# First attention: placement of the small pieces between score groups, and another path for the spread queries

### What does this kernel compute?

```python
def attn_a(x, Wq, Wk, Wq2, Wk2, Wv, Wproj):        # x: layernormed, (32, 256, 128); 16 heads of 8
    q, k, q2, k2, v = (proj(Wq), proj(Wk), proj(Wq2), proj(Wk2), proj(Wv))
    q, k, q2, k2 = (rotary(a, cos, sin) for a in (q, k, q2, k2))
    scores = jnp.einsum('bqhd,bkhd->bhqk', q, k)
    scores2 = jnp.einsum('bqhd,bkhd->bhqk', q2, k2)
    pattern = where(causal, scores / Dh * (scores2 / Dh), 0.0)
    z = jnp.einsum('bhqk,bkhd->bhqd', pattern, v)
    return z.transpose(0, 2, 1, 3).reshape(Bx, Tx, C) @ Wproj.T
x = x + attn_a(layernorm(x), ...)
```

### What does the change do?

TensorE's small pieces are placed at other score groups: the values move from after group 3 to before group 2, the query transposes from before group 3 to before group 4, and turn_xn goes ahead of the key transposes. ScalarE no longer makes the four spread query tiles out of PSUM; it copies the transposed queries once into `q_whole`, and VectorE makes the four tiles from there, two after product 3 and two after product 4. The waits follow: the key transposes wait for the one copy, the wait on `x_added` moves from `values` to `turn_xn`, and `output` waits for the copied values.

```diff
@@ -237,6 +237,7 @@
         straight = sb("straight", [P, PER, 4 * H, DH])
         crossed = sb("crossed", [P, PER, 4 * H, DH])
         roped = sb("roped", [P, PER, 2, HALVES, P])
+        q_whole = sb("q_whole", [P, HALVES * T])
         q_t = [sb(f"q_t{i}", [P, HALVES, 4, T]) for i in range(2)]
         k_t = [sb(f"k_t{i}", [P, HALVES, T]) for i in range(2)]
         v = [sb(f"v{i}", [P, PER, QUADS * (4 * 32 + DH)]) for i in range(2)]
@@ -261,6 +262,7 @@
         terms_done = sem("aa_rotation_terms_done")
         roped_done = sem("aa_roped_done")
         turned = sem("aa_turned")
+        q_copied = sem("aa_queries_copied")
         q_spread = sem("aa_queries_spread")
         k_copied = sem("aa_keys_copied")
         first_done = sem("aa_first_scores_done")
@@ -357,11 +359,11 @@
                                        p_misc[:, T + t * P:T + (t + 1) * P].rearrange("p (q c e) -> p q c e", q=QUADS, e=DH),
                                        ACT.Identity).then_inc(v_copied, 1)
 
-                def spread_queries(g, par, pads):
+                def copy_queries(g):
                     act.wait_ge(turned, 2 * g + 1)
-                    for j in pads:
-                        act.activation(q_t[par][:, :, j, :], p_turn[:, :].rearrange("p (h q) -> p h q", h=HALVES), ACT.Identity,
-                                       scale=own[:, j:j + 1]).then_inc(q_spread, 1)
+                    if later(g):
+                        act.wait_ge(q_spread, 4 * g)
+                    act.activation(q_whole[:], p_turn[:, :], ACT.Identity).then_inc(q_copied, 1)
 
                 def copy_keys(g, par):
                     act.wait_ge(turned, 2 * g + 2)
@@ -387,7 +389,7 @@
                 normalise(1)
                 act.wait_ge(cleared, 2)
                 copy_v(0, 0)
-                spread_queries(0, 0, range(4))
+                copy_queries(0)
                 copy_xt(1)
                 copy_keys(0, 0)
                 normalise(2)
@@ -397,15 +399,14 @@
                     copy_first(g, 1)
                     if later(g):
                         copy_z(g - 1)
+                    if more:
+                        copy_v(g + 1, 1 - par)
                     copy_first(g, 2)
-                    if more:
-                        spread_queries(g + 1, 1 - par, (0, 1))
                     copy_first(g, 3)
                     if more:
-                        spread_queries(g + 1, 1 - par, (2, 3))
+                        copy_queries(g + 1)
                     copy_first(g, 4)
                     if more:
-                        copy_v(g + 1, 1 - par)
                         copy_keys(g + 1, 1 - par)
                     if more >= 2:
                         copy_xt(g + 2)
@@ -443,6 +444,12 @@
                         dve.tensor_tensor(patt[n % LAG][:, b, :, :].rearrange("p h q -> p (h q)"), p_second[(2 * n + b) % ROOMS][:],
                                           first[n % 2][:, b, :], ALU.mult).then_inc(patt_done, 1)
 
+                def spread_queries(g, par, heads):
+                    dve.wait_ge(q_copied, g + 1)
+                    for j in heads:
+                        dve.tensor_scalar(q_t[par][:, :, j, :], q_whole[:].rearrange("p (h q) -> p h q", h=HALVES), own[:, j:j + 1], None,
+                                          ALU.mult).then_inc(q_spread, 1)
+
                 def add_x(g):
                     dve.wait_ge(y_done, g + 1)
                     xs = k["x"][:, at(PER * g, PER), :]
@@ -455,6 +462,8 @@
 
                 rotate(0, 0)
                 rotate(0, 1)
+                dve.wait_ge(own_done, 1)
+                spread_queries(0, 0, range(4))
                 rotate(1, 0)
 
                 def turn(g, par, more):
@@ -466,7 +475,11 @@
                     if later(g):
                         add_x(g - 1)
                     product(g, 3)
+                    if more:
+                        spread_queries(g + 1, 1 - par, (0, 1))
                     product(g, 4)
+                    if more:
+                        spread_queries(g + 1, 1 - par, (2, 3))
                     product(g, 5)
                     if more >= 2:
                         rotate(g + 2, 0)
@@ -482,6 +495,8 @@
                     pe.wait_ge(xn_done, PER * g + PER)
                     if later(g):
                         pe.wait_ge(v_copied, PER * g)
+                    if not isinstance(g, int) or g > 2:
+                        pe.wait_ge(x_added, g - 2)
                     for t in range(PER):
                         mm = pe.transpose(p_misc[:, t * P:(t + 1) * P], xn[:, t, :], k["ident"][:])
                     mm.then_inc(xt_done, 1)
@@ -499,8 +514,6 @@
 
                 def values(g):
                     pe.wait_ge(xt_copied, g + 1)
-                    if not isinstance(g, int) or g > 1:
-                        pe.wait_ge(x_added, g - 1)
                     for t in range(PER):
                         for c in range(4):
                             mm = pe.matmul(p_misc[32 * c:32 * c + 32, T + t * P:T + (t + 1) * P],
@@ -510,7 +523,7 @@
                 def turn_side(g, side):
                     pe.wait_ge(roped_done, PER * g + PER)
                     if side:
-                        pe.wait_ge(q_spread, 4 * g + 4)
+                        pe.wait_ge(q_copied, g + 1)
                     for half in range(HALVES):
                         for t in range(PER):
                             at_col = (half * PER + t) * P
@@ -557,7 +570,7 @@
                 def output(g):
                     pe.wait_ge(z_copied, g + 1)
 
-                    pe.wait_ge(xt_copied, min(g + 3, B) if isinstance(g, int) else g + 3)
+                    pe.wait_ge(v_copied, PER * min(g + 3, B) if isinstance(g, int) else PER * g + 3 * PER)
                     for t in range(PER):
                         for c in range(4):
                             mm = pe.matmul(p_misc[32 * c:32 * c + 32, t * P:(t + 1) * P], z_t[:, t * P + 32 * c:t * P + 32 * c + 32],
@@ -582,22 +595,22 @@
                     scores(g, par, 1)
                     if later(g):
                         z(g - 1, 1 - par, 5)
+                    if more:
+                        values(g + 1)
                     scores(g, par, 2)
                     if later(g):
                         output(g - 1)
                     z(g, par, 0)
-                    if more:
-                        turn_side(g + 1, 0)
                     scores(g, par, 3)
                     z(g, par, 1)
                     if more:
-                        values(g + 1)
+                        turn_side(g + 1, 0)
                     scores(g, par, 4)
                     z(g, par, 2)
+                    if more >= 2:
+                        turn_xn(g + 2)
                     if more:
                         turn_side(g + 1, 1)
-                    if more >= 2:
-                        turn_xn(g + 2)
                     scores(g, par, 5)
                     z(g, par, 3)
                     if more >= 2:
```

### What did one profiled run look like?

The page is one execution under the profiler, slowest core; times in us unless marked ns, Lnnn a source line. Parts: engine busy times, 40 slices in busy tenths (PEclk is TensorE's granted clock), DMA queues, the critical chain, the costliest instruction groups (busy, mean ns, idle before and its releaser), DMA issues. The chain is left out here.

```text
span 1644.8 us, 35123 instructions
## 1 busy us (share of the span) xinstructions
PE 1214.7 (74%) x11324; PEld 803.4 (49%) x11324; DVE 924.6 (56%) x2788; ACT 696.6 (42%) x1450; POOL 734.3 (45%) x712
## 2 busy tenths in 40 slices
PE   1899999999999784588787804459988458877690
PEld 0344444444444382266565604359978235656460
DVE  4576767666666556866561053925654686566102
ACT  0667676767666526022222306445543612222130
POOL 0577777777777700144446310035530014444531
PEclk9999999999999955588878856779995558888895
DMA  5000000000000031011111140000003001111117
GB/s 137 1 1 0 0 0 0 0 0 0 0 0 1 2 102 30 13 41 48 46 42 55 38 115 10 0 10 0 0 1 103 29 14 45 46 45 45 55 36 215
DMA packets 67973, 54.53 MB, mean 33 GB/s; under 512 B 12864, under 2 KB 57280, under 8 KB 67904
## 3 DMA queue, kind: packets, MB, share of 16 engines
q1 hardware_dynamic: 51392, 32.70, 7.3%
q0 software_dynamic: 8192, 16.79, 3.4%
q10 hardware_dynamic: 8320, 4.19, 0.8%
HBM read 32.69 MB, written 20.97 MB: 33 GB/s over the span
## 5 line engine op out<-in xcount | busy, mean ns | idle before, releaser
L319 POOL TENSOR_TENSOR patt_aa<-patt_aa,causal_aa 128x512 f32<-128x512 f32 x256 | 319.2, 1274 | 100.5 <-DVE patt_aa L443 100.5
L443 DVE TENSOR_TENSOR patt_aa<-p_second_aa,first_aa 128x512 f32<-128x512 f32 x384 | 247.4, 686 | 162.9 <-ACT first_aa L376 161.2
L1268 POOL DMA_INDIRECT rows_e<-norm_rows,index_e x128 | 122.8, 959 | 396.6 <-DVE index_e L979 351.2
L376 ACT ACTIVATE first_aa<-p_first_aa 128x512 f32<-128x512 f32 x384 | 208.4, 596 | 146.4 <-PE p_first_aa L534 142.5
L534 PE MATMUL p_first_aa<-q_t_aa,k_t_aa 32*128 32x512 f32 x768 | 217.3, 642 | 30.5 <-ACT first_aa L376 30.5
L534 PE MATMUL p_second_aa<-q_t_aa,k_t_aa 32*128 32x512 f32 x768 | 233.8, 641 | 0.0
L1275 POOL DMA_INDIRECT ffn_rows<-yb_e,index_e x128 | 132.8, 1038 | 120.1 <-ACT yb_e L1239 83.5
L1111 PE MATMUL p_y_e<-w_e,hid_e 128*128 128x128 f32 x1024 | 147.5, 286 | 13.2 <-issue 12.7
L1180 PE MATMUL p_cnt_e<-reach_e,ones_e 128*128 128x240 bf16 x448 | 90.8, 339 | 86.1 <-DVE reach_e L1025 77.7
L1101 PE MATMUL p_h_e<-rows_t_e,w_e 128*128 128x512 f32 x256 | 148.7, 708 | 0.1
L1111 PEld LDWEIGHTS p_y_e<-w_e,hid_e 128*128 128x128 f32 x1024 | 133.7, 201 | 17.2 <-issue 17.1
(11 more groups left out here) (238 smaller groups left out, 2316.9 us busy)
## 6 DMA issues: line engine op xcount, KB each, us to landing
norm_rows<-norm_n SPq DMA_DIRECT2D x32, 256.0 KB, 2.3
w_e<-L_ffn_w SPq DMA_DIRECT2D x32, 256.0 KB
buf_r<-ffn_rows SPq DMA_DIRECT2D x16, 512.0 KB, 6.1
out<-x ACTq DMA_DIRECT2D x8, 512.0 KB, 8.3
rows_e<-norm_rows,index_e POOLq DMA_INDIRECT x128
ffn_rows<-yb_e,index_e POOLq DMA_INDIRECT x128
b_e<-L_ffn_b SPq DMA_DIRECT2D x16, 64.0 KB
lanes<-c_lanes SPq DMA_DIRECT2D x1, 256.0 KB, 3.0
```

The lines of the kernel that those rows point to most:

```text
L319: pool.tensor_tensor(patt[n % LAG][:, b, :, :], patt[n % LAG][:, b, :, :], causal[:, None, :].broadcast_to([P, 4, P]), ALU.mult).then_inc( ...
L376: act.activation(first[n % 2][:, b, :], p_first[b][:], ACT.Identity).then_inc(first_copied, 1)
L443: dve.tensor_tensor(patt[n % LAG][:, b, :, :].rearrange("p h q -> p (h q)"), p_second[(2 * n + b) % ROOMS][:], first[n % 2][:, b, :], ALU. ...
L1268: pool.indirect_dma_start(rows[lpar][:, j, :], None, norm_rows, bass.IndirectOffsetOnAxis(ap=list_of(l, lpar)[:, j:j + 1], axis=0)).then_i ...
```

### What were the times without the change?

| | before |
|---|---|
| device time, median of 3 | 1645.24 us |
| device time of the profiled execution | 1646.64 us |
| its span | 1644.8 us |
| TensorE (PE) busy over the span | 1214.7 us (74%) |
| VectorE (DVE) busy | 924.6 us (56%) |
| ScalarE (ACT) busy | 696.6 us (42%) |
| GpSimd (POOL) busy | 734.3 us (45%) |
| stretch 45 to 568 us, where the turns of the first attention run: TensorE busy | 478.57 of 523.00 us |
| granted TensorE clock in that stretch | 1.00 |

### Did it help?

The edit cost 2.4% of the run time.

The kernel after takes 1684.7 us in the median of 8 runs (1682.2 to 1685.41), the kernel before 1644.83 us in 8 runs beside it. The ratio is 1.0242, with a 95% interval of 1.0231 to 1.0253. The profiled execution took 1679.45 us and its span is 1677.7 us, 32.9 us over the one of before. Its first attention explains all of that: its last matmul of scores starts at 602.1 us in place of 567.3 us, 34.8 us later. In the other executions the kernel took some 5 us more than in the profiled one, at a mean granted clock of 0.838 to 0.845 against 0.847; no trace shows where those 5 us are.

The account below looks back on a forecast made before the run. TensorE was taken as close to the limit, busy 15.01 of 16.36 us a turn. Shorter gaps before groups 3 and 5 gave 0.8 us a turn, 24 us over some 30 turns: 1621 us, range 1610 to 1635.

Parts of the forecast that it names:

- the bound on VectorE's four new multiplies: VectorE, behind products 3 and 4: four multiplies bounded by the nearest row, 0.684 us with a PSUM operand, 2.7 us a turn.
- the small slip: Product 5 and the rotation, at the multiplies' bound: later by about 0.2 us a turn, 6 us in all.
- The way to the other side: Multiplies, by mask contention over SBUF or own length, delay products, masks and rotation over 1 us a turn: 1655 us; slower 0.08.
- The gain from the order of the pieces: TensorE's gaps before groups 3 and 5: work moved out saves 0.8 us a turn, 24 us over some 30 turns.
- The work between groups 2 and 3: Before group 3 copies end at 302.11, query transposes keep TensorE until 302.76; without them the gap loses about 0.55 us.
- the one wait: Before group 5 on TensorE: the wait of 0.28 us for the copied values goes.
- room for four more instructions: VectorE gains four multiplies, at most 2.7 us, which lifts it to at most 13.9 us a turn.
- ScalarE's relief: ScalarE drops about 2.1 us a turn: four spreads of 0.697 us become one copy of about 0.6.

### Why was the prediction wrong?

It forecast 1621 us, a gain of 24 us; the kernel took 1684.7 us, a loss of 40 us.

**The main cause.** VectorE's four multiplies read and write SBUF alone, and in their plain form they and GpSimd's masks take turns, a whole instruction each. A multiply took 1.234 us on average, and 0.48 us where no mask ran. With the same multiplies in a form that also sums their rows, 0.743 us each and not held up by masks, the kernel took 1616.49 us; with the masks left out of the change and nothing done to the multiplies it took 1608.77 us. Leaving the masks out of the kernel before gave 1640.8 us against 1644.52 us, so the masks alone are no such cost.

**The step that failed** was the bound on VectorE's four new multiplies, and with it the small slip that was worked out from it. They were put at 0.684 us each at most, 2.7 us a turn, after a rotation that reads one operand from PSUM. As a price of the work the bound holds, with 0.48 us where no mask ran; it says nothing of an instruction that must wait for another engine, and with the waits a multiply took 1.234 us. VectorE's busy time rose by 4.6 us a turn, from 11.12 to 15.73 us. The slip of product 5 and of the rotation was put at about 0.2 us a turn, and the waits alone cost 2.05 us: 17.52 us against 15.47 us with the waiting removed. The sum had left even the small slip out: 24 us off 1645.24 us is 1621 us, and with its own 6 us of slip it would have been 1627 us.

**The way to the other side** was named, contention with the masks over SBUF (or the multiplies' own length, which was not it), at over 1 us a turn and some 1655 us. It got 8 chances in 100, and it had the loss at 10 us where it was 40 us. Its route was the right one: late products, a late rotation and a late second projection. The largest part came through two waits in which the prediction counted nothing: the second scores of group 5 wait 0.91 us a turn for product 4, and the next group 0 waits 0.68 us for the multiplies themselves. The distance between these two groups was 4.44 us, and 2.78 us with the waiting removed, which is 1.66 of the 2.05 us.

**What held.** The gain from the order of the pieces was put at 0.8 us a turn and 24 us in all. The order alone, with the new path for the queries in both kernels and the waiting removed, gave 0.87 us a turn and 25 us. The work between groups 2 and 3 had indeed been too much: their distance was forecast to fall by 0.55 us and fell by 0.59 us (2.97 to 2.38). That the sum came out so well is in part luck: between groups 4 and 5 it was 0.55 us (3.15 to 2.60) and not the 0.28 us of the one wait, and 0.28 us were lost again between groups 5 and 0 (2.50 to 2.78). That VectorE had room for four more instructions was right too, as long as they do not wait: it took on 13.69 us of work a turn, and with the old order of the pieces the turn took 16.34 us against 16.36 us. The slip of 0.2 us fits multiplies that do not wait: with 0.743 us each a turn took 15.47 us, with 0.48 us each, and no masks, 15.27 us. And ScalarE's relief, put at 2.1 us a turn and measured as 1.72 us (11.08 to 9.36), was rightly given no share in the sum: the kernel with the new path, the old order and multiplies that do not wait gained 0.2% (ratio 0.998, 0.9969 to 0.9991).

**What stays open.** The profiled execution was 32.9 us longer than before, all of it in the first attention; the other executions were some 5 us longer still, and no trace places those. The runs show that the two engines wait for each other and what removes the waits, not the part of the chip that they wait for.

### What carries over to other kernels?

Before work is moved to VectorE beside a GpSimd that is busy for three quarters of the time, ask whether the new instruction has all its operands in SBUF, and in which form it runs: the plain multiply and the one that also sums had the same operands, and only the plain one waited for the masks. The free time of both engines in the windows view does not show that they can use it together. An instruction that is slower by itself but never waits (here 0.743 us and 0.084 us against 0.48 us) can be the better one by far. And a price taken from another row is safe only if that row is of the same form, has its operands in the same memories and ran beside the same neighbours.

### What did the runs show that was not expected?

- The waiting goes both ways and is booked as busy time. A multiply beside masks took up to 1.502 us in place of 0.48 us, a mask up to 1.47 us in place of 1.27 us, and neither has an idle note for it. VectorE at 15.73 of 17.52 us busy looked like a full engine and wasn't one: the lines of the four multiplies make up 4.88 us of it, and 1.75 us in the kernel without masks.
- TensorE's busy time misleads too. It rose from 15.01 to 16.38 us a turn with the same pieces. The 768 matmuls of the second scores kept their mean of 641 ns, but covered 279.9 us in place of 233.8 us, as they overlap less while some of them wait for product 4.
- Form and not amount of data decides it. The product (PSUM and SBUF in, SBUF out) stayed at 671 to 693 ns beside the masks, and the multiply with a row sum at 733 to 748 ns, with the same 128x512 f32 tiles.
- The multiply with a row sum shows as two records, 0.743 us and a read of the accumulator of 0.084 us. Two such multiplies began 0.67 us apart (306.68 and 307.35).
